# A gated cross-attention and mixture-of-experts layer: contraction rests in the two row halves of the array, third pieces on VectorE, row scatters spread

## The chip, the core and the metric

The kernel runs on one core of a Trainium2 chip. The metric is the time of one execution on the device in microseconds, as the median of several runs. The engines are TensorE (PE; its weight loads are listed apart as PEld), VectorE (DVE), ScalarE (ACT), GpSimd (POOL) and SyncE (SP, which here only starts transfers). Each engine works through its own list in program order, and semaphores order the lists against each other.

## What is computed

2048 tokens of 256 features (16 blocks of 128) and 2048 context tokens of 192 features pass through one layer, in fp32:

```python
# B=16 batches, 128 tokens, D=256; y = ctx_768 with 192 features; 16 heads of 16
q = layernorm(x) @ Wq.T;  k, v = split(y @ Wkv.T)      # contraction over 256, and over 192
a = softmax(where(pad_mask, q*scale @ k.T, -1e9)) @ v
x = x + tanh(g_xattn) * a
h = layernorm(x)
s, e = top_2(h @ w_router)                              # 8 experts, softmax of the two logits
moe = sum_k s_k * ((silu(proj) * gate) @ fc2[e_k]),  proj, gate = split(h @ fc1[e_k])
x = x + tanh(g_ffn) * (moe + (silu(h @ gate_w) * (h @ up_w)) @ down_w)
```

## The kernel before

The 16 blocks are treated as 8 pairs (`G = 8`, pair `g`, half `j`). Attention is a software pipeline: the loop `for s in range(2, G + 2)` is unrolled in every engine's list, and in pass `s` each engine works on several pairs at once: projections of pair `s`, scores of `s-2`, the values product and the residual of `s-3`, the second normalization and the router of `s-4`, places and weights of the expert rows of `s-5`, the scatter of the rows to DRAM of `s-6`. The order inside a pass is written out by hand. After the loop come the last pairs, a table of row places, the shared feed-forward part and 39 expert tiles; the change touches none of these but the order of the scatters.

Projections. The 192 context features lie as two chunks of 96 partitions (`ctx_s`, `wk_s`, `wv_s`). `keys` (line 1336) makes four matmuls of 96 rows, two column halves `c` by two chunks `k`, into bank 5 (`ps_kq`); `values_proj` (line 1374) makes four into bank 6 (`ps_v`). Each fp32 matmul of 256 columns shows as two matmul records in the trace. In pass `s` the PE list is: `queries(s-1)`, `scores(s-2,1,0)`, `max_t(0)`, `values(s-3,1,·)`, `scores(s-2,1,1)`, router, `normed_t(s)`, `keys(s)`, `values_t(1)`, `scores_t(s-2,0,0)`, `max_t(1)`, `values_proj(s)`, `scores_t(s-2,0,1)`, `scores(s-1,0,0)`, and from there the values product, `tokens_t` and the rest up to the next `queries`. `scores` is line 1399, `scores_t` line 1432, the values product line 1448.

Pieces. Scores are made exactly from bf16 pieces. For queries and for keys, ACT copies the product to a first piece (`first`, line 620), DVE subtracts it (`rest`, line 931), ACT copies the rest to a second piece (`second`, line 624), and POOL subtracts that to give the third (`third`, line 523: both inputs and the output in SBUF, 128x512). The pieces are then copied by transfers into `stacks`: six rows for the queries and three for the keys from SP (`stack_q` line 378, `stack_k` line 371), three for the keys from POOL (`stack_k_high`, line 532). SP issues in order, so the last query row waits for the third piece; `scores(s-1,0,0)` waits for all of them.

VectorE's pass is: `maxima(0,0)` (line 937, the maximum over keys of eight heads from PSUM), `places` (1020), `norm2` twice (973, line 980), `maxima(0,1)`, `attended(0)`, `pieces(0)`, `residual(0)`, `maxima(1,0)`, `rest` of the queries, `weights` (1040), `maxima(1,1)`, `logits`, `pieces(1)` (939, its first instruction is line 945), `choice` and `chosen` (991, 1004), `attended(1)`, `rest` of the keys, `residual(1)`. `choice` and `chosen` do work in passes 5, 7 and 9, `places` and `weights` in passes 6 and 8; TensorE may not start `scores(1,1)` before `maxima(1,0)`, nor `scores(0,1)` before `maxima(0,0)`.

GpSimd's pass is: `power2(0)` (line 500, a reciprocal root for the second normalization), `dispatch(s-6)` (line 503: four indirect transfers, line 515), `power2(1)`, `third` of the keys, `stack_k_high(s)`, `third` of the queries.

Ahead of the loop VectorE does `rest` of pair 0's keys and queries, then `stats(4, B)` (line 896: statistics of the 12 remaining blocks, in the loop of line 898), whose root on GpSimd ends in `first_norm(4, B, 3)`; only then `maxima(0,0,0)` follows.

## Time and profile before

| | us |
|---|---|
| median of 3 runs | 336.27 (335.77 to 336.81) |
| the profiled execution | 336.78 |
| its span, first to last instruction | 334.9 |
| mean granted TensorE clock, share of 2.4 GHz | 0.978 |
| TensorE busy | 311.6 (93%) |
| VectorE busy | 245.6 (73%) |
| ScalarE busy | 169.8 (51%) |
| GpSimd busy | 130.1 (39%) |

Times inside the profile are counted in microseconds from the start of the span. The first pass of the loop begins near 23, the last ends near 150; the expert tiles run from 195 to 300. A timeline row gives the start, the duration (of all `xN` instructions of that row together), the engine, the source line, the operation with output and input, and in brackets how long the engine had been idle and what released it. Matmuls overlap: a group's duration runs to the end of its last matmul, while the next group may start before. A row of the windows view gives, for one stretch, the busy time and the number of instructions of PE, PEld, DVE, ACT and POOL, the granted clock as a share of 2.4 GHz, the share of the DMA engines and GB/s. A row of the page's part 6 gives a group of transfers: count, size of one, and the median time from issue to landing.

### The profile page before, as it was taken

The page shows a single profiled execution, that of the slowest core. Times are in us where ns is not written, and L with a number is a line of the kernel's source. Part 1 is how long each engine was busy: PE and PEld are TensorE (multiplying, and loading weights), DVE is VectorE, ACT ScalarE, POOL GpSimd, SP SyncE. Part 2 cuts the span into 40 slices and gives each one's busy share as a digit, 9 for nine tenths or more (in the row PEclk, how much of TensorE's full clock was granted, in tenths as well). Part 3 has the DMA queues.
Part 4 walks back from the last instruction along what each step waited for, and adds up shares of the span by engine and source line. Part 5 has one row for each costly group of instructions (what it writes and reads, how often), then busy time and mean ns, then how long its engine had stood idle before and what let it go on. Part 6 is the DMA issues. An engine that isn't in the chain of part 4 may idle for free.

```text
span 334.9 us, 8077 instructions
## 1 busy us (share of the span) xinstructions
PE 311.6 (93%) x2505; PEld 253.4 (76%) x2505; DVE 245.6 (73%) x728; ACT 169.8 (51%) x322; POOL 130.1 (39%) x151
## 2 busy tenths in 40 slices
PE   8958989999899979998999989999999999999986
PEld 8747767778788865665466768898889889888875
DVE  5567568798989896887679977666666766633795
ACT  2534747677677662546486335445444444424131
POOL 5741323232373826133772065833343334331000
PEclk9998999999999997998799999999999999999999
DMA  7986595765667574310227202233333333203941
GB/s 226 267 226 203 161 242 185 193 186 152 184 177 211 154 208 143 96 68 17 96 96 174 63 20 82 89 109 104 89 110 97 90 84 108 77 16 118 415 159 63
DMA packets 33061, 46.52 MB, mean 139 GB/s; under 512 B 5471, under 2 KB 27107, under 8 KB 32514
## 3 DMA queue, kind: packets, MB, share of 16 engines
q1 hardware_dynamic: 24994, 26.15, 28.1%
q0 software_dynamic: 4320, 10.92, 10.1%
q10 hardware_dynamic: 3712, 8.98, 8.3%
q8 instruction: 22, 0.36, 0.5%
q14 instruction: 13, 0.11, 0.1%
HBM read 21.55 MB, written 12.62 MB: 102 GB/s over the span
## 4 chain that ended last, share of the span: by engine, by line
PE 49%; DVE 22%; issue 10%; DMA 8%; POOL 4%; SPq 3%; ACT 3%; POOLq 0%; DVEq 0%
PE ps L1693 26%; DVE mx L937 3%; DVE x_all L1306 3%; DMA stacks<-work 3%; DVE fc_lo L1149 3%; PE ps L1742 3%; PE ps L1665 2%; PE ps L1359 2%; PE ps L1399 2%; PE ps L1380 2%; POOL dispatched L515 2%; PE ps L1432 2%; SPq L378 2%; PE ps L1524 2%; DMA stacks<-mx_t 2%
## 5 line engine op out<-in xcount | busy, mean ns | idle before, releaser
L571 POOL DMA_INDIRECT expert_rows<-v_s,slot_u x39 | 38.3, 981 | 59.2 <-ACT v_s L841 46.8
L937 DVE TENSOR_REDUCE mx<-ps 128x8 f32<-128x1024 f32 x32 | 39.1, 1222 | 12.6 <-PE ps L1399 11.7
L655 ACT ACTIVATE probs<-ps 128x1024 f32<-128x1024 f32 x32 | 32.6, 1019 | 14.1 <-PE ps L1432 14.1
L1256 DVE TENSOR_TENSOR act<-ps,sil 128x256 f32<-128x256 f32 x39 | 16.6, 425 | 29.4 <-ACT sil L834 29.3
L834 ACT ACTIVATE sil<-ps 128x256 f32<-128x256 f32 x39 | 15.0, 384 | 41.4 <-PE ps L1693 41.2
L1693 PE MATMUL ps<-fc_hi,xs_hi 128*128 x78 | 34.2, 439 | 1.2 <-DVE xs_lo L1237 1.2
L523 POOL TENSOR_TENSOR work<-work 128x512 bf16<-128x512 f32 x16 | 18.5, 1154 | 34.1 <-ACT work L624 33.9
L1693 PE MATMUL ps<-fc_hi,xs_lo 128*128 x78 | 30.8, 394 | 0.0
L1693 PE MATMUL ps<-fc_lo,xs_hi 128*128 x78 | 30.7, 394 | 0.0
L841 ACT ACTIVATE v_s<-ps,wt 128x256 f32<-128x256 f32 x39 | 18.5, 474 | 19.4 <-PE ps L1693 19.4
L1399 PE MATMUL ps<-stacks 96*128 96x128 bf16 x256 | 20.1, 222 | 6.5 <-DVE mx L937 5.7
L1399 PEld LDWEIGHTS ps<-stacks 96*128 96x128 bf16 x256 | 15.8, 99 | 11.1 <-DVE mx L937 7.6
L1693 PE MATMUL ps<-fc_hi,act_hi 128*128 x78 | 22.3, 285 | 0.2 <-DVE act_lo L1267 0.2
L1432 PEld LDWEIGHTS ps<-stacks 99*128 99x128 bf16 x256 | 16.4, 99 | 7.9 <-issue 3.2
L1693 PE MATMUL ps<-fc_lo,act_hi 128*128 x78 | 22.0, 282 | 0.0
L1693 PE MATMUL ps<-fc_hi,act_lo 128*128 x78 | 21.9, 281 | 0.0
L1432 PE MATMUL ps<-stacks 99*128 99x128 bf16 x256 | 20.1, 223 | 1.9 <-DMA stacks<-mx_t 1.2
L500 POOL TENSOR_TENSOR rs<-ve,mhalf 128x1 f32<-128x1 f32 x16 | 9.0, 563 | 27.8 <-DVE ve L970 27.8
L1448 PE MATMUL ps<-probs,v_s 128*32 128x128 f32 x512 | 18.5, 277 | 1.1 <-DVE att L959 0.7
L1265 DVE CAST act_hi<-ps 128x256 fp32r<-128x256 f32 x39 | 16.5, 423 | 3.5 <-PE ps L1742 3.4
L515 POOL DMA_INDIRECT dispatched<-row_s,slot_u x16 | 16.1, 1006 | 7.4 <-issue 4.1
L1267 DVE TENSOR_TENSOR act_lo<-ps,act_hi 128x256 fp32r<-128x256 f32 x39 | 16.6, 424 | 1.3
(217 smaller groups left out, 832.2 us busy)
## 6 DMA issues: line engine op xcount, KB each, us to landing
stacks<-work SPq DMA_DIRECT2D x75, 128.0 KB, 3.7
xs_in<-dispatched SPq DMA_DIRECT2D x39, 129.0 KB, 2.1
fc_s<-in_fc ACTq DMA_DIRECT2D x8, 512.0 KB, 3.6
stacks<-work POOLq DMA_DIRECT2D x18, 128.0 KB, 4.4
fc_s<-in_fc ACTq DMA_DIRECT2D x8, 256.0 KB, 4.2
stacks<-expert_rows SPq DMA_DIRECT2D x2, 1024.0 KB, 5.9
probs<-expert_rows SPq DMA_DIRECT2D x2, 1024.0 KB, 10.0
ctx_s<-in_ctx_t SPq DMA_DIRECT2D x8, 192.0 KB, 3.4
```

The lines of the kernel that those rows point to most:

```text
L515: nc.gpsimd.indirect_dma_start(xs, bass.IndirectOffsetOnAxis(slot_u[:, g, m:m + 1], 0), rows_of[g][:, m, :], None, bounds_check=NULL_ROW + ...
L523: nc.gpsimd.tensor_tensor(out[:, 2, :], rest, out[:, 1, :], ALU.subtract).then_inc(ready, 1)
L571: nc.gpsimd.indirect_dma_start(ys, bass.IndirectOffsetOnAxis(dst_u[:, r:r + 1], 0), y_out[:, r, :], None, bounds_check=2 * T - 1, oob_is_e ...
L655: nc.scalar.activation(probs[:, 2 * j + h], ps_t, ACT.Exp, scale=HD ** -0.5).then_inc(probs_ok[j][h], 1)
L841: nc.scalar.activation(y_out[:, r, :], ps[:, 5 + r % 2, 0:D], ACT.Copy, scale=wt[:, r:r + 1]).then_inc(y_ok, 1)
L937: nc.vector.reduce_max(mx[:, j, 8 * h:8 * h + 8], ps_s, AX_X).then_inc(max_ok[j][h], 1)
L1256: nc.vector.tensor_tensor(act[:, par], ps[:, 2 + par, FI:2 * FI], sil[:, par], ALU.mult).then_inc(act_ok, 1)
L1267: nc.vector.tensor_tensor(act_lo[:, par], whole, act_hi[:, par].bitcast(F32), ALU.subtract).then_inc(actt_ok, 1)
L1399: last = nc.tensor.matmul(ps_s[:, n, :], q_st[at], k_st[at], start=True, stop=True)
L1432: last = nc.tensor.matmul(ps_t[:, n, :], k_st[at], q_st[at], start=True, stop=True)
L1448: last = nc.tensor.matmul(ps_o[row:row + VW, blk:blk + P], v_s[:, g % 2, j, VW * head:VW * head + VW], probs[:, 2 * j + h, n, :], start=Tr ...
L1693: ins = nc.tensor.matmul(out, a, b, start=first and n == 0, stop=last and n == 2)
```

## The change

- The context features become one chunk of 128 partitions and a rest of 64. The host puts the rest twice, in partitions 0 to 63 and again in 64 to 127. The keys read the rest from rows 0 to 63 of the array, the values from rows 64 to 127; `ctx_s`, `wk_s`, `wv_s` and their transfers grow from 96 to 128 partitions.
- On TensorE the full-height matmuls (`keys_main`, `values_main`) are separated from the 64-row ones (`keys_rest`, `values_rest`), which alternate: key, value, key, value, behind `max_t(1)`.
- `third` moves from GpSimd to VectorE: ahead of the loop behind `rest` of pair 0; in the loop, keys behind `norm2`, queries behind `pieces(1)`. `weights` moves from ahead of `maxima(1,1)` to behind that, and `rest` of the keys from ahead of `residual(1)` to behind it.
- ScalarE does `norm1` and the first exponential ahead of `first` of the keys.
- GpSimd issues the four scatters of a pair in parts: two, two, none or one, one, two, around `power2(1)` and `stack_k_high`.

```diff
-            def dispatch(g):
+            def dispatch(g, first, last):
                 u = g // 2 if g < 6 else g - 3
-                if g == units[u][0]:
+                if g == units[u][0] and first == 0:
...
-            third(0, kst, k_rest, k_ok[1], k_pc, k_ok[2])
-            third(0, qst, q_rest, q_ok[1], q_pc, q_ok[2])
             power1(4, B, 3)
-            third(1, kst, k_rest, k_ok[1], k_pc, k_ok[2])
-            third(1, qst, q_rest, q_ok[1], q_pc, q_ok[2])
             for s in range(2, G + 2):
+                early = 2 if s % 2 else 1
                 if live(s - 3):
                     power2(s - 3, 0)
                 if live(s - 6):
-                    dispatch(s - 6)
+                    dispatch(s - 6, 0, early)
                 if live(s - 3):
                     power2(s - 3, 1)
+                if live(s - 6):
+                    dispatch(s - 6, early, 2 * early)
                 if live(s):
-                    third(s, kst, k_rest, k_ok[1], k_pc, k_ok[2])
                     stack_k_high(s)
-                    third(s, qst, q_rest, q_ok[1], q_pc, q_ok[2])
+                if live(s - 6):
+                    dispatch(s - 6, 2 * early, 4)
...
@@ ScalarE, in the loop
+                if live(s) and s > 2:
+                    norm1(s)
+                if live(s - 3):
+                    exp(s - 3, 0, 0)
+                    max_t(s - 3, 1)
                 if live(s - 1):
                     first(s - 1, k_done, kst, k_pc, k_ok[0])
-                if live(s - 3):
-                    max_t(s - 3, 1)
-                    exp(s - 3, 0, 0)
-                if live(s):
+                if s == 2:
                     norm1(s)
@@ VectorE
+            def third(g, taken, rest, second, out, ready):
+                ve.wait_ge(second, g + 1)
+                if g:
+                    ve.wait_ge(taken[(g - 1) % 2], copied(taken, g - 1))
+                nc.vector.tensor_tensor(out[:, 2, :], rest, out[:, 1, :], ALU.subtract).then_inc(ready, 1)
...
             rest(0, ps_q0, q_ok[0], q_pc, q_ok[2], q_rest, qr_ok)
+            third(0, kst, k_rest, k_ok[1], k_pc, k_ok[2])
+            third(0, qst, q_rest, q_ok[1], q_pc, q_ok[2])
             ve.wait_ge(x_rest, 16)
             stats(4, B)
...
                     norm2(s - 4, 1)
+                if live(s - 1):
+                    third(s - 1, kst, k_rest, k_ok[1], k_pc, k_ok[2])
...
-                if live(s - 5):
-                    weights(s - 5)
...
                     pieces(s - 2, 1)
+                if live(s - 1):
+                    third(s - 1, qst, q_rest, q_ok[1], q_pc, q_ok[2])
+                if live(s - 5):
+                    weights(s - 5)
...
+                if live(s - 3):
+                    residual(s - 3, 1)
                 if live(s):
                     rest(s, ps_kq, k_ok[0], k_pc, k_ok[2], k_rest, kr_ok)
-                if live(s - 3):
-                    residual(s - 3, 1)
@@ TensorE
+                for c in range(2):      # keys_main
+                    nc.tensor.matmul(ps_kq[:, TG * c:TG * c + TG], wk_s[:, 0, c, :], ctx_s[:, g % 2, 0, :],
+                                     start=c == 0, stop=False)
+            def keys_rest(g, c):
+                last = nc.tensor.matmul(ps_kq[:, TG * c:TG * c + TG], wk_s[0:HK, 1, c, :], ctx_s[0:HK, g % 2, 1, :],
+                                        start=False, stop=c == 1)
+            def values_rest(g, j):
+                last = nc.tensor.matmul(ps_v[:, D * j:D * j + D], ctx_s[HK:P, g % 2, 1, P * j:P * j + P],
+                                        wv_s[HK:P, 1, :], start=False, stop=j == 1)
...
                     normed_t(s)
-                    keys(s)
+                    keys_main(s)
...
+                if live(s):
+                    values_main(s)
+                if live(s - 2):
                     max_t(s - 2, 1)
                 if live(s):
-                    values_proj(s)
+                    for c in range(2):
+                        keys_rest(s, c)
+                        values_rest(s, c)
```

## Rows read from the trace of the kernel before

**Rows 1.** Windows, pass 7 and pass 8, columns as told above.
```profile
103.20:118.90 15.70, 14.13 (x184) 12.03 (x181) 13.92 (x52) 10.35 (x18) 9.10 (x11) 1.00 0.70 189
118.90:134.00 15.10, 14.06 (x132) 9.94 (x133) 11.56 (x32) 6.75 (x12) 7.95 (x10) 0.89 0.60 180
```

**Rows 2.** Timeline of TensorE in pass 7, from `scores(5,1,1)` to `scores(6,0,0)`.
```profile
107.10 0.62 PE L1399 MATMUL ps<-stacks 96*128 96x128 bf16 x8 [0.29 <-DVE mx L937]
...
108.89 1.89 PE L1346 MATMUL ps<-ctx_s,wk_s 96*128 96x256 f32 x8
110.62 0.60 PE L1457 MATMUL ps<-ident,ot_s 128*128 128x128 f32 x4
...
111.77 1.99 PE L1380 MATMUL ps<-wv_s,ctx_s 96*128 96x256 f32 x8
113.60 0.61 PE L1432 MATMUL ps<-stacks 99*128 99x128 bf16 x8
114.31 0.62 PE L1399 MATMUL ps<-stacks 96*128 96x128 bf16 x8
```

**Rows 3.** Timeline of TensorE, the 32-column values product and what follows it.
```profile
115.20 1.08 PE L1448 MATMUL ps<-probs,v_s 128*32 128x128 f32 x32
116.21 0.62 PE L1432 MATMUL ps<-stacks 99*128 99x128 bf16 x8
```

**Rows 4.** Timeline of VectorE at the end of pass 7.
```profile
109.08 0.49 DVE L945 TENSOR_SCALAR mx_pc<-mx 128x16 bf16<-128x16 f32 x1
...
110.02 0.17 DVE L949 TENSOR_TENSOR mx_pc<-mx_rest,mx_pc 128x16 bf16<-128x16 f32 x1
...
114.19 0.15 DVE L970 TENSOR_SCALAR ve<-mv 128x1 f32<-128x1 f32 x1
114.97 1.23 DVE L937 TENSOR_REDUCE mx<-ps 128x8 f32<-128x1024 f32 x1 [0.62 <-PE ps L1399]
```

**Rows 5.** Timeline of SP, and the page's part 6: query rows into the stacks.
```profile
106.94 3.84 SPq L378 DMA_DIRECT2D stacks<-work  x6
...
stacks<-work SPq DMA_DIRECT2D x75, 128.0 KB, 3.7
```

**Rows 6.** Timeline of GpSimd: two third pieces and a scatter.
```profile
94.56 1.09 POOL L515 DMA_INDIRECT dispatched<-row_s,slot_u  x1 [0.19 <-issue]
...
100.59 1.16 POOL L523 TENSOR_TENSOR work<-work 128x512 bf16<-128x512 f32 x1 [0.48 <-ACT work L624]
...
108.39 1.15 POOL L523 TENSOR_TENSOR work<-work 128x512 bf16<-128x512 f32 x1 [2.69 <-ACT work L624]
```

**Rows 7.** Timeline of VectorE: the same instructions beside a busy GpSimd and without.
```profile
84.32 0.75 DVE L1030 TENSOR_TENSOR slot_p<-oh,slot 128x64 f32<-128x64 f32 x1
...
88.16 0.17 DVE L945 TENSOR_SCALAR mx_pc<-mx 128x16 bf16<-128x16 f32 x1
...
95.23 0.41 DVE L945 TENSOR_SCALAR mx_pc<-mx 128x16 bf16<-128x16 f32 x1
...
100.56 1.66 DVE L980 TENSOR_SCALAR row_h<-x_all,mv,rs 128x256 f32<-128x256 f32 x2
...
118.15 0.73 DVE L980 TENSOR_SCALAR row_s<-x_all,mv,rs 128x256 f32<-128x256 f32 x2 [0.27 <-issue]
...
151.61 0.22 DVE L1030 TENSOR_TENSOR slot_p<-oh,slot 128x64 f32<-128x64 f32 x1
```

**Rows 8.** Timeline of VectorE ahead of the loop.
```profile
13.46 0.69 DVE L931 TENSOR_TENSOR work<-ps,work 128x512 f32<-128x512 f32 x1 [1.18 <-ACT work L620]
14.07 4.01 DVE L898 BATCH_NORM_STATS2 st<-x_all 128x6 f32<-128x256 f32 x12
```

**Rows 9.** Chain that ended last, ahead of the loop: start, us, what.
```profile
3.47 3.96 DMA x_all<-in_x
...
14.19 0.64 ACT work L624
...
22.63 1.24 DVE mx L937
```

More of the change, by code:

```diff
@@ L509, in dispatch @@
                     pool.wait_ge(dup_ok[1], units[u][-1] + 1)
-                for m in range(4):
-                    if (g, m) == (G - 4, 1):
-                        power2(G - 1, 0)
-                    if (g, m) == (G - 3, 0):
-                        power2(G - 1, 1)
+                for m in range(first, last):
                     nc.gpsimd.indirect_dma_start(
@@ L517, in dispatch @@
                         bounds_check=NULL_ROW + P - 1, oob_is_err=False).then_inc(scat[u == 1], 16)
-            def third(g, taken, rest, second, out, ready):
-                pool.wait_ge(second, g + 1)
-                if g:
-                    pool.wait_ge(taken[(g - 1) % 2], copied(taken, g - 1))
-                nc.gpsimd.tensor_tensor(out[:, 2, :], rest, out[:, 1, :], ALU.subtract).then_inc(ready, 1)
             def stack_k_high(g):
@@ L1335, in _, with keys_main @@
         def _(pe):
-            def keys(g):
+            def keys_main(g):
                 if g == 0:
@@ L1344, in keys, with values_main @@
                 for c in range(2):
-                    for k in range(2):
-                        last = nc.tensor.matmul(ps_kq[:, TG * c:TG * c + TG], wk_s[:, k, c, :], ctx_s[:, g % 2, k, :],
-                                                start=k == 0, stop=k == 1)
-                last.then_inc(k_done, 1)
+                    nc.tensor.matmul(ps_kq[:, TG * c:TG * c + TG], wk_s[:, 0, c, :], ctx_s[:, g % 2, 0, :],
[3 more added lines that the diff above has]
+                                        start=False, stop=c == 1)
+                if c:
+                    last.then_inc(k_done, 1)
+            def values_main(g):
+                if g == 0:
+                    pe.wait_ge(wv_in, 16)
+                pe.wait_ge(xnt_ok, g + 1)
+                for j in range(2):
+                    nc.tensor.matmul(ps_v[:, D * j:D * j + D], ctx_s[:, g % 2, 0, P * j:P * j + P], wv_s[:, 0, :],
+                                     start=j == 0, stop=False)
+            def values_rest(g, j):
+                last = nc.tensor.matmul(ps_v[:, D * j:D * j + D], ctx_s[HK:P, g % 2, 1, P * j:P * j + P],
+                                        wv_s[HK:P, 1, :], start=False, stop=j == 1)
+                if j:
+                    last.then_inc(v_done, 1)
             def queries(g):
@@ L1372, in normed_t @@
                 last.then_inc(xnt_done, 1)
-            def values_proj(g):
-                if g == 0:
-                    pe.wait_ge(wv_in, 16)
-                pe.wait_ge(xnt_ok, g + 1)
-                for j in range(2):
-                    for k in range(2):
-                        last = nc.tensor.matmul(ps_v[:, D * j:D * j + D], ctx_s[:, g % 2, k, P * j:P * j + P],
-                                                wv_s[:, k, :], start=k == 0, stop=k == 1)
-                last.then_inc(v_done, 1)
             def scores(g, j, h):
@@ L1565, in _ @@
             normed_t(0)
-            keys(0)
+            keys_main(0)
+            for c in range(2):
+                keys_rest(0, c)
             queries(0)
-            keys(1)
-            values_proj(0)
+            keys_main(1)
+            values_main(0)
+            for c in range(2):
+                keys_rest(1, c)
+                values_rest(0, c)
             normed_t(1)
-            values_proj(1)
+            values_main(1)
+            for j in range(2):
+                values_rest(1, j)
             scores(0, 0, 0)
```

29 lines of the change are left out of this document (17 added, 12 removed).

## The prediction, made before the changed kernel was run

> **What bounds the kernel now.** I read the windows first, by pass of the loop, because the page's shares mix the loop with the expert tiles, which the change doesn't touch. Pass 7 takes 15.7 us, with TensorE busy for 14.13 and VectorE for 13.92 [rows 1]; ScalarE and GpSimd have a third or more free. So two engines are nearly full and hand work to each other, and a saving on one counts only as far as the other, and the transfers between them, can follow. I then followed pass 7 in the timelines. I call U the start of `scores(5,1,1)`, 107.10, and M the start of the next `maxima(0,0)`, 114.97 [rows 2, 4].
>
> From M to U VectorE leads: both scores groups in between wait for its maxima, and U itself does, "0.29 <-DVE mx" [rows 2]. From U to M, 7.87 us, TensorE leads: it runs 6.50 us of matmuls to `scores_t(0,1)` at 113.60, reaches `scores(6,0,0)` at 114.31, and VectorE, ready at 114.19+0.15 = 114.34, waits 0.62 for it [rows 2, 4]. A third limit lies close behind in the same stretch: SP issues six query rows from 106.94 in 3.84 us, the last from about 110.1, and the median such transfer lands 3.7 after its issue, so at 113.8, half a microsecond before `scores(6,0,0)` [rows 2, 5].
>
> **TensorE's part.** Keys and values take 110.62-108.89 = 1.73 and 113.60-111.77 = 1.83, 3.56 together [rows 2]. Afterwards the full-height halves take half of 1.73 each, 1.73 in all. Each of the four 64-row matmuls is 0.43 long alone, two passes of 0.22. No row shows two matmuls in different row halves at once. The nearest is the 32-column product, where column groups run side by side: 32 records in 1.08 us, 0.03 each, where the four full-width transposes at 110.62 take 0.60, 0.15 each [rows 2, 3]. For switching, the group behind the 32-column product starts 1.01 after it, 0.07 before its end, where the group behind the keys starts 1.89-1.73 = 0.16 before their end [rows 2, 3]: 0.1 is lost on leaving, and I allow the same on entering, 0.2. From below: if the halves pair fully and switching is free, the rests take 0.86, and the saving is 3.56-2.59 = 0.97. From above: if nothing overlaps the total is 3.66, a loss of 0.1. I take the middle that program order gives: key, value, key, value start in order, each in two passes, so only the second pass of one lies beside the first of the next; that is five of them, 1.08, and with the 0.2 the total is 3.0. The saving is 0.55 a pass of the loop, nearer to the overlap that rows 3 show than to none.
>
> The Trainium skill (TensorEngine Tiling (Array Packing), Key Properties) says that changing the tiling mode drains the engine, which speaks against this change, since each pass now enters and leaves one more mode. The trace agrees at the one place it shows, the 0.1 above; by a drain of a whole latency, 0.16 at either end, the sum would be 0.1 a pass worse.
>
> **What lets the 0.55 through.** Six passes, 2 to 7, project keys and values.
>
> In passes 5 and 7 VectorE also picks the top two. It is ready for M at 114.34 now. The third piece of the queries adds 0.61, the distance of a 128x512 subtraction to its successor, 14.07-13.46 [rows 8]. What it gets back: `pieces(1)` began with an instruction of 0.49 that takes 0.17 where GpSimd is idle, and ended when GpSimd's third piece (108.39 to 109.54) did, so 0.32 goes [rows 4, 6, 7]. Ready becomes 114.63, and M can come only 114.97-114.63 = 0.34 sooner.
>
> In pass 6 `weights` no longer stands before `maxima(1,1)` but where VectorE had time; TensorE's 0.55 comes through.
>
> In passes 2 to 4 I count nothing, because of the last query row. Its third piece came from GpSimd at 109.54, before SP reached it at 110.1. Now it follows `pieces(1)`, whose last instruction ended at 110.19; less 0.32 and plus 0.69 it ends at 110.56 [rows 4, 8]. So the last row is issued 0.4 later, and at the median lands at 114.3, no sooner than `scores(6,0,0)` starts now. Landings range widely and the weights of the feed-forward part are loaded in the early passes, so there I let the transfer hold (0.4 lost to 0.55 gained in each), and in passes 5 to 7, without these loads, TensorE or VectorE. Behind that SP wait stand only the next row of maxima and the key rows, which are not late today.
>
> ScalarE's new order costs nothing: it is busy for 10.35 of 15.7 [rows 1], and `norm1` fills its wait for `scores_t(0,0)`. `weights` behind the third piece frees the first scatter later; on GpSimd `power2(1)` is queued behind that, and it waits for `residual(1)`, at the pass's end, in any case.
>
> From U to M: 0.34+0.55+0.34 = 1.2 gained.
>
> **From M to U.** The third piece of the keys adds 0.61 to VectorE's leading stretch. Against it, the two normalizations took 1.66 beside GpSimd's third piece of 100.59 and 0.73 without [rows 7]: 0.93 goes in passes 5 and 7, a gain of 0.32 each. In passes 6 and 8 the slot product falls from 0.75 to 0.22 [rows 7], a loss of 0.08 each. In passes 2 to 4 I count nothing (0.6 lost to 0.3 gained in pass 4, the first with normalizations). Together 0.5 gained. The piece waits for ScalarE's second key piece, which ScalarE reaches behind one exponential while VectorE does maxima and normalizations; I count no wait. If it came, `maxima(0,1)` and with it `scores(1,0)` are queued behind.
>
> Scatters hold VectorE too: the 0.41 instruction at 95.23 ended with the scatter of 94.56 [rows 6, 7], 0.24 more than alone. They now reach into the normalizations, the slots and the last `weights`. Between none hit (0) and six (1.5) I take 0.4 lost.
>
> **Ahead of the loop.** Here the change costs. The 12 statistics start at 14.07 [rows 8] and lead, through GpSimd's root, to the first maxima at 22.63, all in the chain [rows 9]. Now two third pieces go ahead of them: the first ends VectorE's share at 14.68, the second waits for ScalarE's second piece, 14.19+0.64 = 14.83, and the statistics start at 15.44, 1.37 later. GpSimd's root waits for VectorE there, so nothing hides it. Also `wk`, `wv` and the context of pair 0 grow by a third, 192 KB more, issued before the second pair's blocks, whose transfer of 3.96 us begins the chain [rows 9]; the whole queue ahead of it is some 1.3 MB, so 0 to 15% of 3.96, or 0 to 0.6. I take 0.3. Lost: 1.7.
>
> **The sum.** 1.2+0.5-0.4-1.7 = -0.4: slower by 0.4. The profiled execution took 336.78 for a span of 334.9, 0.5 above the median of 336.27; a difference of the span carries over to the median, so 336.7, rounded to 336.6: no change, as 0.3%, 1.0 us, is about what a measurement of this kernel can tell. Its own range is 335.4 to 337.9.
>
> **Rivals.** *The saving gets through.* If transfers land well under the median and the halves pair fully, 0.55 to 0.97, say 0.75, passes in 2, 3, 4 and 6, with 0.34 in 5 and 7: 3.7, plus 0.5, less 1.4 at the start and 0.2 for scatters: 2.6 faster, 333.7. For it: TensorE's wait for query rows is small in this profile. Against it: the landing computed above.
>
> *The halves don't pair*, so the change does not do what it says: four 64-row matmuls in a line. U to M then loses 0.1 in six passes, 0.6, and the sum is 0.5-0.6-0.4-1.7 = -2.2: 338.5. For it: no row of this trace shows row halves at once. Against it: column groups do run at once. It decides where the pairing falls below about one pass in four.
>
> *The clock falls once more*, the rival on the slow side that needs no fault in the sum. In pass 8 the granted clock averages 0.89 over 15.1 us, that is 3.3 us at the lower of the two levels, 1.2 GHz, and some 1.7 us lost [rows 1]; TensorE had been idle for 1.0 of that stretch. A TensorE with 0.55 less to do in passes where VectorE or a transfer leads waits more, and also waits 1.4 longer ahead of the first maxima. From one more such fall on, 336.6+1.7 = 338.3. Against it: pass 7 idles 1.6 of 15.7 at full clock.
>
> **Chances.** Forecast 0.38, saving gets through 0.36, halves don't pair 0.10, clock 0.16. The forecast's middle (0.31) and the faint end of the faster case (0.03) put 0.34 within 0.3%; 0.33 of the faster case and 0.02 of the forecast fall below, 0.35; the rest, 0.31, above. Signs are mixed, so the range reaches to both sides: 333.0 to 339.2; the likeliest case's own stands above.
>
> **What would show it.** Key and value rests: their records in pairs with starts nearly equal and a stretch of 1.0 to 1.3, or, if not paired, 1.7 or more. VectorE's third pieces at 0.69 and no wait of its own for GpSimd in `pieces(1)` and the normalizations. `scores(·,0,0)` released by "DMA stacks<-work" in passes 2 to 4. First maxima at 24 to 24.6 instead of 22.63. A mean granted clock below that of the run before would speak for the last rival. The prediction is wrong if the start costs nothing, or if passes 3 to 7 together shorten by more than 3 us.

## The result and the profile after

The changed kernel takes 342.96 us, median of ten runs, beside 336.31 for the kernel before: ratio 1.021, 95% interval 1.0174 to 1.0245. Timed a second time it took 341.60 beside 336.31, ratio 1.0137 (1.0091 to 1.0184). It is slower by 5 to 7 us where I had forecast no change. Its profiled execution took 345.13 for a span of 343.2, at the upper end of its runs (341.45 to 345.13), so the rows below show some 2 us more than the median. The medians here count every execution, the ratios leave out those more than 1.5% above the fastest of their kernel, and the profiles of e3, e4, e5, m4 and n1 each caught one of these.

I cut the loop at the starts of the `queries` groups in TensorE's timeline, the first line of a pass. The first number is the start of `queries(1)`; then come the lengths of passes 2 to 7, and last what is left from `queries(7)` to the end of the span. (Rows 1 end pass 7 at 118.90; `queries(7)` starts at 119.89, so the table's pass is 1 us longer.) The other kernels of the table come in the experiments.

| kernel | start | 2 | 3 | 4 | 5 | 6 | 7 | behind |
|---|---|---|---|---|---|---|---|---|
| before | 24.73 | 14.45 | 16.25 | 15.73 | 16.34 | 15.73 | 16.66 | 215.0 |
| changed | 27.42 | 15.42 | 17.55 | 16.56 | 15.78 | 15.33 | 20.97 | 214.2 |
| changed, second profile | 26.93 | 15.05 | 17.11 | 15.43 | 16.35 | 15.33 | 21.64 | 213.9 |
| scatters alone | 26.13 | 15.51 | 15.94 | 16.04 | 16.34 | 15.79 | 21.80 | 214.5 |
| halves alone | 25.55 | 15.44 | 18.70 | 15.27 | 16.18 | 15.23 | 16.52 | 214.2 |
| halves alone, second profile | 26.18 | 15.50 | 15.74 | 15.80 | 16.17 | 15.23 | 16.53 | 212.6 |
| thirds alone | 26.28 | 21.44 | 15.33 | 15.91 | 16.47 | 16.64 | 16.39 | 212.5 |
| changed, scatters as before | 26.72 | 14.44 | 15.73 | 15.84 | 16.11 | 16.63 | 16.22 | 215.7 |
| changed, odd passes' scatters as before | 26.74 | 15.49 | 15.59 | 15.41 | 15.88 | 15.32 | 16.56 | 215.5 |
| loop thirds, weights in the old place | 24.92 | 15.56 | 21.28 | 14.97 | 16.00 | 15.49 | 16.47 | 215.0 |

Of the 8.3 us that the two first spans differ by, 2.7 are there before pass 2, 3.1 come in passes 2 to 4, 1.0 is given back in 5 and 6, 4.3 are lost in pass 7, and 0.8 is given back behind it. Beside the start it is pass 7 that stands out in both profiles of the changed kernel. The windows of its passes 3, 6 and 7, columns as in rows 1:

```profile
42.84:60.39 17.55, 15.08 (x174) 11.33 (x171) 12.29 (x31) 10.21 (x16) 2.81 (x5) 0.90 0.69 182
...
92.73:108.06 15.33, 14.04 (x181) 11.41 (x179) 13.97 (x38) 11.31 (x19) 4.86 (x7) 1.00 0.64 176
108.06:129.03 20.97, 15.35 (x196) 12.65 (x193) 16.03 (x55) 10.49 (x18) 9.25 (x11) 0.96 0.65 188
```

Neither TensorE nor VectorE is full in pass 7 any more, 15.35 and 16.03 of 20.97, and the granted clock is 0.96 over it. Pass 3 has a clock of 0.90, to which I come back. Where TensorE rests, its timeline shows:

```profile
116.26 1.08 PE L1367 MATMUL ps<-wv_s,ctx_s 128*128 128x256 f32 x4
117.27 0.24 PE L1432 MATMUL ps<-ident_b,mx_pc 128*48 128x128 bf16 x1
117.44 0.48 PE L1357 MATMUL ps<-ctx_s,wk_s 64*128 64x256 f32 x1
117.44 0.48 PE L1372 MATMUL ps<-wv_s,ctx_s 64*128 64x256 f32 x1
117.76 0.38 PE L1357 MATMUL ps<-ctx_s,wk_s 64*128 64x256 f32 x1
117.76 0.38 PE L1372 MATMUL ps<-wv_s,ctx_s 64*128 64x256 f32 x1
117.97 0.38 PE L1357 MATMUL ps<-ctx_s,wk_s 64*128 64x256 f32 x1
117.98 0.38 PE L1372 MATMUL ps<-wv_s,ctx_s 64*128 64x256 f32 x1
...
118.50 0.62 PE L1449 MATMUL ps<-stacks 99*128 99x128 bf16 x8
119.47 0.62 PE L1416 MATMUL ps<-stacks 96*128 96x128 bf16 x8 [0.34 <-DMA stacks<-work]
...
122.27 0.61 PE L1474 MATMUL ps<-ident,ot_s 128*128 128x128 f32 x4
127.29 1.08 PE L1489 MATMUL ps<-ident,row_s 128*128 128x128 f32 x4 [4.42 <-DVE row_s L981]
```

Two things are to be seen. The row halves run side by side: key rest (L1357) and value rest (L1372) start in the same 10 ns, and the four pairs take from 117.44 to 118.50. And `tokens_t` (L1489), at the end of the pass, waits 4.42 us for L981, which is `norm2`. VectorE's timeline says what that waited for:

```profile
126.46 0.73 DVE L981 TENSOR_SCALAR row_s<-x_all,mv,rs 128x256 f32<-128x256 f32 x2 [3.99 <-DMA dispatched<-row_s,slot_u]
```

It waited for the landing of a row scatter. GpSimd's timeline has the scatter and the reciprocal root (L500) ahead of it:

```profile
113.96 1.03 POOL L511 DMA_INDIRECT dispatched<-row_s,slot_u  x1 [0.19 <-issue]
115.30 1.34 POOL L511 DMA_INDIRECT dispatched<-row_s,slot_u  x1 [0.30 <-issue]
119.56 0.56 POOL L500 TENSOR_TENSOR rs<-ve,mhalf 128x1 f32<-128x1 f32 x1 [2.92 <-DVE ve L971]
120.31 1.02 POOL L511 DMA_INDIRECT dispatched<-row_s,slot_u  x1 [0.19 <-issue]
121.64 0.98 POOL L511 DMA_INDIRECT dispatched<-row_s,slot_u  x1 [0.30 <-issue]
```

and the chain of waits runs through the last of them (start, us, what):

```profile
121.64 4.72 DMA dispatched<-row_s,slot_u
...
126.46 0.42 DVE row_s L981
...
127.29 1.08 PE ps L1489 x4
```

So in pass 7 the last two scatters of pair 1 are queued behind `power2(4,1)`, which waits until 119.56 for the residual of the pass's end. They are issued at 120.31 and 121.64, and the last lands 4.72 later. `norm2(4)` writes the normalized rows of pair 4 where those of pair 0 lay; its line says `ve.wait_ge(scat[0], 64 * 2)`, all eight scatters of pairs 0 and 1, which raise one semaphore. (Pair 1's rows lie beside pair 0's and are not overwritten until `norm2(5)`. Whether a semaphore for each pair would take the wait away was not tried.) In the kernel before the four scatters were issued back to back from 110.24, ahead of `power2(4,1)`:

```profile
114.20 0.97 POOL L515 DMA_INDIRECT dispatched<-row_s,slot_u  x1 [0.30 <-issue]
115.18 0.59 POOL L500 TENSOR_TENSOR rs<-ve,mhalf 128x1 f32<-128x1 f32 x1
```

There the four landed 3.0 to 3.7 after issue, so the last at 117.2 or later, and `norm2(4)` began at 118.15 [rows 7]. The wait was met with less than 1 us to spare.

Ahead of the loop VectorE's timeline answers to rows 8:

```profile
8.75 0.75 DVE L892 BATCH_NORM_STATS2 st<-x_all 128x6 f32<-128x256 f32 x2 [1.15 <-DMA x_all<-in_x]
...
15.29 1.47 DVE L932 TENSOR_TENSOR work<-work 128x512 bf16<-128x512 f32 x2
16.68 4.01 DVE L892 BATCH_NORM_STATS2 st<-x_all 128x6 f32<-128x256 f32 x12
...
25.31 1.22 DVE L938 TENSOR_REDUCE mx<-ps 128x8 f32<-128x1024 f32 x1 [0.20 <-DVE er_f L1084]
```

The two third pieces take 16.68-15.29 = 1.39 in front of the twelve statistics, and the second x load came 1.3 later than its 3.47+3.96 = 7.43 of rows 9. The first maxima are 2.7 late in this profile. Not all of that need be the change's: in the profile of e3 below, whose start is that of the kernel before, they come at 24.02, 1.4 late.

### The profile page after: what moved, and what is told of

It is laid out like the page before. It is cut to its first block, busy times and chain, and to the rows that moved or that the text cites. A ratio compares the mean times of both kernels' runs of the same rounds, so it can differ in the third digit from the quotient of the medians.

```text
span 343.2 us, 8079 instructions
## 1 busy us (share of the span) xinstructions
PE 309.1 (90%) x2505; PEld 247.3 (72%) x2505; DVE 248.4 (72%) x744; ACT 170.4 (50%) x322; POOL 112.6 (33%) x135
## 3 DMA queue, kind: packets, MB, share of 16 engines
q1 hardware_dynamic: 25538, 26.74, 27.7%
## 4 chain that ended last, share of the span: by engine, by line
PE 46%; DVE 24%; DMA 11%; issue 9%; POOL 5%; ACT 4%; SPq 1%; DVEq 0%; POOLq 0%; ACTq 0%
PE ps L1722 24%; DVE mx L938 4%; DMA stacks<-mx_t 4%; POOL dispatched L511 3%; PE ps L1386 3%; DVE x_all L1313 3%; DVE fc_lo L1156 3%; PE ps L1771 2%; PE ps L1694 2%; PE ps L1416 2%; DMA expert_rows<-v_s,slot_u 2%; PE ps L1449 2%; PE ps L1541 2%; DMA x_all<-in_x 2%; PE ps L1357 1%
## 5 line engine op out<-in xcount | busy, mean ns | idle before, releaser
L522 POOL DMA_DIRECT2D stacks<-work x18 | 9.8, 551 | 49.4 <-PE ps L1449 49.4
L500 POOL TENSOR_TENSOR rs<-ve,mhalf 128x1 f32<-128x1 f32 x16 | 9.0, 562 | 39.1 <-DVE ve L971 39.0
L925 DVE TENSOR_TENSOR work<-ps,work 128x512 f32<-128x512 f32 x16 | 11.0, 687 | 12.8 <-ACT work L612 12.8
```

## Experiments: the parts one by one

The theory after this reading: about 4 us from the scatters in pass 7, 1.4 from the third pieces ahead of the loop, about 1 from the larger loads, something in passes 2 to 4, and a gain of half a microsecond each in passes 5 and 6. The rival of each point stands in the expectations. "As before" means the kernel before; `e`, `k`, `m` and `n` name the runs.

**The scatters alone (e3)**, put into the kernel before:

```diff
+                early = 2 if s % 2 else 1
                 if live(s - 3):
                     power2(s - 3, 0)
                 if live(s - 6):
-                    dispatch(s - 6)
+                    dispatch(s - 6, 0, early)
                 if live(s - 3):
                     power2(s - 3, 1)
+                if live(s - 6):
+                    dispatch(s - 6, early, 2 * early)
```

with the rest of a pair's scatters behind `stack_k_high(s)`.

> The kernel before with the spread scatters alone; third pieces stay on GpSimd, no row halves. Theory of the late landing: norm2 of pair 4 waits for DMA here too, and the time rises by 3 to 5 us, from 336.3 to about 340. Rival (the scatters were harmless and only the rest of the change loses): 336 to 337. If it is above 341, the third pieces on GpSimd between the scatters delay them more than in the changed kernel.

Measured: 341.21 beside 335.71, ratio 1.0137 (1.0084 to 1.0189). Pass 7 takes 21.80, and the row is there again:

```profile
124.98 0.73 DVE L985 TENSOR_SCALAR row_s<-x_all,mv,rs 128x256 f32<-128x256 f32 x2 [3.75 <-DMA dispatched<-row_s,slot_u]
```

By the ratio the scatters alone cost about 4.6 us, as the theory says; here the rest of the change is absent.

**The scatters taken back out of the change (e1).**

```diff
                 if live(s - 6):
-                    dispatch(s - 6, 0, early)
+                    dispatch(s - 6, 0, 4)
                 if live(s - 3):
                     power2(s - 3, 1)
```

and the other two calls are left out.

> The changed kernel with one edit: GpSimd issues all four row scatters of a pair between power2(s-3,0) and power2(s-3,1), as in the kernel before. Theory (the spread scatters make norm2 of pair 4 wait for the last scatters of pair 1, which land at 126.4 us in the trace of the changed kernel, and pass 7 takes 20.97 us between its queries where the pass ahead took 15.33): that stretch falls back to 16.5 us, and the time falls by about 4 us, from 343 to 339. Rival (the pass is long because the granted clock fell to 0.89 there for another reason, or TensorE's work is late anyway): 342 to 343, and the stretch stays at 20 us or more.

Measured: 341.29 beside 335.71, ratio 1.0169 (1.0112 to 1.0227). Pass 7 falls from 20.97 to 16.22 as expected, but the time hardly falls, and the expectation of 339 missed. The table shows a part of the reason: pass 6 now takes 16.63 instead of 15.33. In the whole change the spread scatters gave something in pass 6.

**What that was (m3).** Only the odd passes issue all four scatters early; the even ones stay spread.

```diff
-                early = 2 if s % 2 else 1
+                early = 4 if s % 2 else 1
```

(the later calls then issue what is left).

> The changed kernel with the scatters of odd passes issued all four ahead of power2(s-3,1) as before, those of even passes spread as in the change. Theory (the spread is worth 1.3 us in pass 6, where the weights come later on VectorE and four scatters in a row hold back power2(3,1), and costs 4.5 us in pass 7): pass 6 takes 15.3 us, pass 7 16.2, and the time is 3 to 4.5 us below the changed kernel, 338 to 339.5. Rival (pass 7 is long whichever of its scatters are late): pass 7 stays at 20 us.

Measured: 340.58 beside 336.00, ratio 1.0114 (1.0033 to 1.0196). Both passes are short now, 15.32 and 16.56, and `norm2(4)` waits for nothing:

```profile
119.24 0.73 DVE L981 TENSOR_SCALAR row_s<-x_all,mv,rs 128x256 f32<-128x256 f32 x2
```

The passes are as the theory has them; the median stays 1 to 2 us above what it gave, with a wide interval.

**The third pieces alone (e5)**, put into the kernel before, with the weights behind the queries' one as in the change.

```diff
+            third(0, kst, k_rest, k_ok[1], k_pc, k_ok[2])
+            third(0, qst, q_rest, q_ok[1], q_pc, q_ok[2])
             ve.wait_ge(x_rest, 16)
             stats(4, B)
...
                     pieces(s - 2, 1)
+                if live(s - 1):
+                    third(s - 1, qst, q_rest, q_ok[1], q_pc, q_ok[2])
+                if live(s - 5):
+                    weights(s - 5)
```

> The kernel before with the third pieces on VectorE alone (and the weights behind them); 96-row loads, no halves, scatters as before. Theory: 1.4 us are lost ahead of the loop, where two third pieces of 0.69 us stand in front of the twelve statistics; in the loop their 0.69 us is about paid back by the locked instructions that get faster: 336.5 to 338. Rival (VectorE is the bound in each pass and each third piece is in its way): 7 passes by 0.6 us more, 340 or above. Other rival (the freed GpSimd lets VectorE run ahead): 334 to 335.5.

Measured: 338.31 beside 335.71, ratio 1.0074 (1.0037 to 1.0110); just above the theory's range and below the rival's 340. (Its "locked instructions" are those that rows 7 show longer beside a busy GpSimd.) Pass 6 takes 16.64. Pass 2 of this profile, 21.44, ran at a granted clock of 0.56 behind a rest of 4.12 ahead of `scores(0,0,1)`; no other profile has this, so it is not put down to the change.

**The third pieces of pairs 1 to 7 alone (n1).** The two of pair 0 stay on GpSimd and `weights` goes back ahead of the fourth maxima.

> The kernel before with the third pieces of pairs 1 to 7 on VectorE and nothing else: those of pair 0 stay on GpSimd, and the weights stay in their old place on VectorE, ahead of the fourth maxima. Theory (of the 2.6 us that the third pieces alone cost, the start has 1.4 and the weights that move behind the third piece of the queries 0.9, by holding back the scatters and power2(3,1) in pass 6): pass 6 takes 15.3 to 15.8 us and the time is 335 to 336.5, that of the kernel before. Rival (the third pieces are in VectorE's way in each pass): 338 or above.

Measured: 336.24 beside 336.42, ratio 1.0022 (0.9988 to 1.0055): no difference that can be measured. In the loop the third pieces cost nothing that shows; what e5 lost lies, as far as these two ratios can tell, in the start and the place of the weights. For the weights, GpSimd's timelines of pass 6, first e5 (pass from 95.43), the first scatter and `power2(3,1)`:

```profile
105.05 1.08 POOL L515 DMA_INDIRECT dispatched<-row_s,slot_u  x1 [5.72 <-DVE row_s L1049]
...
110.02 0.58 POOL L500 TENSOR_TENSOR rs<-ve,mhalf 128x1 f32<-128x1 f32 x1
```

then n1 (pass from 92.73):

```profile
99.50 1.09 POOL L515 DMA_INDIRECT dispatched<-row_s,slot_u  x1 [2.89 <-DVE row_s L1055]
...
105.22 0.58 POOL L500 TENSOR_TENSOR rs<-ve,mhalf 128x1 f32<-128x1 f32 x1
```

From the pass's start the first scatter comes after 9.62 and 6.77, `power2(3,1)` behind four scatters in a row after 14.59 and 12.49, and the passes take 16.64 and 15.49. That is what the spread scatters repaired in pass 6: the changed kernel's first scatter comes as late as e5's, after 9.64, but with one scatter ahead of it `power2(3,1)` comes after 11.07.

**The row halves alone (e4, and unaltered once more m2)**: loads of 128 rows, the keys' and values' matmuls as in the change, ScalarE's order and the residual's place with them; third pieces and scatters as before.

> The kernel before with the row halves alone (loads of 128 rows, keys_main, values_main, the paired rests, and the order of ScalarE and of the residual that goes with them); third pieces on GpSimd and scatters as before. Theory: the larger loads put back the second x load by 1.3 us at the start, passes 2 to 4 lose up to 2 us where keys_rest and values_rest stand behind the wait for the maxima's rows, and passes 5 to 7 gain 0.5 us each: 336 to 338.5. Rival A (the halves are a gain wherever TensorE is the bound, and the losses of passes 2 to 4 belong to the third pieces): 333.5 to 335. Rival B (switching between whole array and halves costs more than it saves): above 339.

> The row halves alone, unaltered, once more. If the 18.7 us of pass 2 in its first profile belong to it, this profile has 18 us or more there and the median is about 338; if they are chance, 15.6 to 16.2 us there, and a median of 334 to 336 says that the halves by themselves gain.

(Where the quotations of m2, m1 and n2 say pass 2, they mean pass 3 in the code's counting, the stretch behind `queries(2)`.) Measured: e4 337.89 beside 335.71, ratio 1.0045 (1.0001 to 1.0089); m2 336.78 beside 336.00, ratio 1.0015 (0.9972 to 1.0058). By themselves the halves give nothing that can be measured, although passes 5 and 6 are 0.2 and 0.5 shorter in both profiles. The two profiles differ in pass 3, 18.70 and 15.74, and what differs is the landing of the first maxima's rows, which SP's timeline has issued at 43.88 and 44.58. In e4 they come after 6.6, and TensorE rests ahead of `scores_t(1,0,0)`:

```profile
50.48 0.83 PE L1443 MATMUL ps<-stacks 99*128 99x128 bf16 x8 [2.55 <-DMA stacks<-mx_t]
51.11 2.02 PE L1361 MATMUL ps<-wv_s,ctx_s 128*128 128x256 f32 x4
```

in m2 after 5.1:

```profile
49.66 0.62 PE L1443 MATMUL ps<-stacks 99*128 99x128 bf16 x8 [1.03 <-DMA stacks<-mx_t]
```

Behind the rest of 2.55 the four records of L1361 take 2.02, where their like take 1.08 above; the granted clock of that pass is 0.91. The changed kernel's own pass 3 is of the same kind, with a rest of 1.77 and a clock of 0.90. Against it the window of pass 3 in e1, whose rest is 1.00:

```profile
41.16:56.89 15.73, 13.46 (x174) 10.57 (x171) 12.31 (x31) 10.21 (x16) 2.81 (x5) 1.00 0.76 203
```

The same work keeps TensorE busy for 13.46 here and for 15.08 there [the window of 42.84 above], and the pass is 1.8 longer. Among the 13 profiles with the halves in the change's order, pass 3 takes 15.6 to 15.7 at a clock of 1.00 in six, 17.1 to 17.6 at 0.90 in three (both of the changed kernel, and n2), and 18.7 to 19.4 in four. Of the five with the old keys (m1 aside) one has it, n1: rest 2.51, pass 21.28. In these five the rest was 0.8 to 1.0 but for n1; with the halves it was never under 1.0, since TensorE is through the keys up to 0.9 sooner and their second half now stands behind the wait. That the halves make the fall more frequent, 7 of 13 against 1 of 5, is likely by this, but not settled by so few: without e3, e4, e5, m4 and n1 it is 5 of 11 against none of 2. The times of all executions leave it open too. Over 337.5 us took 7 of 9 of the halves alone against 2 of 20 of the kernel before in e4's group, but 4 of 12 against 6 of 23 in m2's.

**The larger loads alone (m1)**: 128 rows loaded, all eight matmuls in the old places, two of each group now on 128 rows and two on 64, alternating.

```diff
                     for k in range(2):
+                        rows = (P, HK)[k]
-                        last = nc.tensor.matmul(ps_kq[...], wk_s[:, k, c, :], ctx_s[:, g % 2, k, :], ...
+                        last = nc.tensor.matmul(ps_kq[...], wk_s[0:rows, k, c, :], ctx_s[0:rows, g % 2, k, :], ...
```

> The kernel before with the loads of the changed one alone: 128 rows of context and weights, the last 64 features twice, and the same eight matmuls each for keys and values in the old places (the second four on 64 rows, not side by side). Theory of the loads (a third more bytes put back the x load at the start and the transfers of passes 2 and 3): 337 to 338.5, as the row halves alone took, and the maxima's rows of pass 2 take 6.5 us or more from issue to the scores behind them. Rival (the loads are harmless, and the halves lose by the place of the rests): 335.5 to 336.5, with those rows at 5.2 to 5.4 us as in the kernel before.

Measured: 345.46 beside 336.00, ratio 1.0268 (1.0205 to 1.0331). Both theories missed, because the edit had a cost of its own. TensorE's timeline of pass 3:

```profile
49.36 2.48 PE L1347 MATMUL ps<-ctx_s,wk_s 128*128 128x256 f32 x8
51.77 0.66 PE L1459 MATMUL ps<-ident,ot_s 128*128 128x128 f32 x4
```

Eight records that took 1.73 to the next group [rows 2] take 51.77-49.36 = 2.41, 0.68 more. Each matmul is two records, so they change height three times within the group and once at its end: 0.17 us a change. Two groups in each of the passes 2 to 7 make 8.2 us, and the four groups ahead of them add to it; measured are 9.5. On the loads the run says one thing only: its rows of maxima land 5.3 after issue (47.30 to 52.62), so larger loads alone need not delay them.

## Experiments: the start and the clock

**The first third pieces on GpSimd (e2), the second x load ahead of the context (e6), each in the changed kernel.**

> The changed kernel with one edit: the two third pieces of pair 0 stay on GpSimd, which rests then; those of the other pairs stay on VectorE. Theory (1.4 us of third pieces stand ahead of the twelve statistics, and TensorE rests for 2.5 us between scores(0,0,0) and scores(0,0,1) behind them): that rest becomes 1.1 us, TensorE spends less time at the lower clock after it, and the time falls by 1.4 to 3 us. Rival (the start is hidden by what follows): within 0.5 us of the changed kernel.

> The changed kernel with one edit: SyncE issues the second x load ahead of the first context load instead of behind the values' weights. Theory (the larger loads hold back that load, 5.27 us from issue to landing where it took 3.96): it lands by 7 us instead of 8.7, the statistics of pair 1 start 1.3 us earlier, and the time falls by 0.5 to 1.3 us, since the third pieces stand in the way of the rest. Rival (the keys of pair 0 wait for the context then): nothing, or up to 1 us slower.

Measured beside 336.31, and beside 341.60 for the changed kernel in the same group: e2 341.47, ratio 1.0133 (1.0069 to 1.0198); e6 342.86, ratio 1.0205 (1.0159 to 1.0252). Neither gives anything, so both theories missed. In e2 the rest between the first two scores does shrink from 2.53 to 1.32 as expected, and pass 7 still takes 20.94. (In e6 it takes 19.08: there `norm2(4)` started 3.5 after the last scatter's issue, in the other profiles with late scatters 4.8 to 5.9.) In e6 the statistics of pair 1 do start at 7.94 instead of 8.75, but `queries(0)` starts at 11.72 instead of 11.29, since the context comes later, and nothing is left of it. (The unaltered kernel of this group:)

> The changed kernel unaltered, once more, so that the edits of this group stand beside it on one chip and its profile can be laid beside a second one. All theories: 341.5 to 345. Theory of the late scatters: pass 7 takes 19 us or more between its queries here too. Theory of chance (that pass was long in the one profile only): 17 us or less.

**Three edits together (e7)**: e1, e2 and e6 in one kernel.

> The changed kernel with three edits: scatters as before, the third pieces of pair 0 on GpSimd, the second x load ahead of the context. Theory (the three losses add up, and the row halves then bring their 0.5 us in passes 5 to 7): 335 to 337.5 where the kernel before takes 336. Rival (row halves and third pieces lose in the loop as well): 339 or above. If it is below 334, the halves bring more than the loop's three passes.

Measured: 338.61 beside 336.31, ratio 1.0052 (1.0014 to 1.0090), between the theory and the rival. Passes 6 and 7 take 16.64 and 16.61. Together the edits bring back 3 us of the 5.3 of this group, which neither e1 nor e2 did alone. **m4**, m3 with the first third pieces on GpSimd:

> The same with the third pieces of pair 0 on GpSimd as well. Theory (the start then loses 1.4 us less than in the run beside it): 336.5 to 338. Rival (passes 2 and 3 wait for transfers that come no sooner): as the run beside it, 338 to 339.5.

gave 337.91 beside 336.00, ratio 1.0067 (1.0030 to 1.0104). By the medians the first third pieces are worth 2.7 here, where pass 7 doesn't wait for the scatters, and nothing in e2, where it does; the intervals of m3 and m4 overlap, so this is a hint and no more.

**A clock kept up ahead of the loop**: small matmuls of ones into an unused bank in TensorE's rests there, in the kernel before (k1), the changed one (k2) and e1 (k3).

```diff
             scores(0, 0, 0)
+            keep(40)
             scores(0, 0, 1)
```

> The kernel before with 64 more small bf16 matmuls of ones into an unused bank, put into the rests of TensorE ahead of the loop (14 before normed_t(1), 10 behind it, 40 behind scores(0,0,0)). They compute nothing that is read. Theory (the clock falls to its lower level behind those rests, and pair 1's queries take 3.0 us where the others take 1.95): the granted clock stays at 1.00 from 10 to 40 us and the time falls by 1 to 2 us, to about 334.5. Rival (VectorE sets the pace there whatever the clock): no change, 336.

> The changed kernel with such matmuls in its longer rests ahead of the loop (24, 10, 16 and 40). Theory (about half of the loss is the lower clock after those rests, since the mean granted clock of its runs is 0.955 to 0.975 where the kernel before has 0.974 to 0.995): 2 to 4 us faster than the changed kernel, 338 to 340; pass 7 stays at 20 us. Rival (the clock is a symptom: whoever waits there waits anyway): within 0.7 us of the changed kernel, 341.5 to 343.

> The same matmuls, and the four scatters of a pair issued as in the kernel before. Theory of the late scatters: 3.5 to 4.5 us faster than the changed kernel with the matmuls alone, 335 to 336.5. If it is less than 2 us faster, what pass 7 loses is given back behind it.

Measured beside 336.02: k1 336.02, ratio 1.0019 (0.9986 to 1.0051); k2 344.31, ratio 1.0272 (1.0227 to 1.0316); k3 340.77, ratio 1.0160 (1.0116 to 1.0204). The windows show that the clock was kept, first the changed kernel's, then k2's:

```profile
25.00:40.00 15.00, 11.49 (x93) 9.04 (x97) 9.15 (x18) 8.05 (x15) 0.00 (x0) 0.78 0.62 179
```

```profile
25.00:40.00 15.00, 12.38 (x147) 9.78 (x145) 11.74 (x20) 9.11 (x16) 0.00 (x0) 1.00 0.69 197
40.00:60.00 20.00, 16.25 (x177) 12.55 (x177) 13.37 (x35) 11.42 (x18) 3.46 (x7) 0.91 0.71 182
```

At 1.00 from 10 to 40 us neither kernel is faster; k2 lies above even its rival's 343, and k3 above its theory. k2 begins pass 3 at 39.76, three microseconds sooner than the changed kernel's 42.84, and then meets the transfers: its maxima's rows take 7.1 (42.66 to 49.76), TensorE rests 3.05, and the clock falls there instead. A higher clock ahead of the loop is worth nothing that shows, then; where it falls in pass 3 it costs, and a TensorE that comes sooner rests longer there. k3 against k2, the same rests filled in both, is the cleanest price of the scatters inside the change: 3.5 us, as that theory had it.

**All that looked useful (k4)**: e7, the small matmuls, and in passes 2 to 4 `values_main` and both rests ahead of `scores_t(·,0,0)`.

> The changed kernel with the scatters as before, the third pieces of pair 0 on GpSimd, the second x load ahead of the context, the small matmuls (24, 10, 16 and 18), and in passes 2 to 4 the values' first part and both rests ahead of scores_t(·,0,0), where TensorE waits 1 to 2.6 us for the maxima's rows. Theory: the row halves save about 0.6 us in each of the passes 2 to 7 and the start costs nothing more: 332 to 334, faster than the kernel before. Rival (passes 2 to 4 end on the transfers anyway): 334.5 to 336.

Measured: 340.05 beside 336.02, ratio 1.0114 (1.0062 to 1.0167). That is above the theory and the rival. The wait for the maxima's rows is gone from TensorE's timeline, but passes 2 to 4 take 15.73, 17.15 and 15.90, the first two at a granted clock of 0.89 and 0.90. That what fills the rest stands in the way of what the rows release is a guess.

**The change with its three losses out (n2)**: halves, loop thirds on VectorE, weights and scatters as before.

> The same with the row halves: the changed kernel with scatters as before, the third pieces of pair 0 on GpSimd and the weights in their old place. Theory (with the three losses taken out, what is left are the passes 5 to 7, of which each is 0.3 to 0.5 us shorter): 334.5 to 336. Rival (late transfers in pass 2 take it back): 336 to 338.

Measured: 339.87 beside 336.42, ratio 1.0072 (1.0020 to 1.0125), above the theory and the rival. Passes 5 to 7 take 16.53, 15.32 and 16.11, but in the profile pass 3 takes 17.40, at a clock of 0.90 behind a rest of 1.62. No version ran faster than the kernel before.

## Why the prediction was wrong, step by step

**The scatters: the step that failed.** The sum had 0.4 for them, between 0 and 1.5, for instructions of VectorE that run beside a scatter. It moved them past `power2` and asked only whom a scatter slows while it is issued, not who waits for it to land. The wait was in the code, the rows of pair 4 lie in pair 0's buffer, and the prediction's own words would have found it: GpSimd's `power2(1)` waits "for `residual(1)`, at the pass's end, in any case", so whatever is moved behind it is issued at the pass's end, and `norm2` is the first thing of the next. None of its signs of being wrong looked there. The price: 4.2 to 5.1 us in pass 7 in five of the six profiles with late scatters (2.4 in e6), of which about 1 may be given back behind it (214.2 and 213.9 against 215.0, though that stretch varies from 212.5 to 216.2 without late scatters). By time it is 4.6 us by e3's ratio and 3.5 by k3 against k2.

**The third pieces and weights.** The step "it waits for `residual(1)`, at the pass's end, in any case" fails where four scatters stand ahead of it: e5's `power2(3,1)` came at once after the last scatter, and pass 6 was 1.15 longer than n1's. In the changed kernel the spread hides that (pass 6 15.33), so it was not missing from the sum, but the prediction had not seen that two parts of the change belong together. The rest of the step held: the pieces take 0.69 (L932), and n1 shows no loss from them in the loop.

**The halves.** The saving is right, in part by luck. I took 3.0 for keys and values, between 2.6 and 3.7. After: keys' first part 0.87 (1.03 less the 0.16 by which groups overlap), values' 1.01 (116.26 to 117.27), the pairs 1.06, together 2.9 of 3.56; the saving is 0.6 where I took 0.55. They pair fully, which I gave as the bound from below, not by the second pass only: four pairs alone are 0.86 where I took 1.08. Entering and leaving cost 0.2, as allowed: the first pair takes 0.32 and the last 0.31 to what follows, the others 0.21. Against that, the full-height parts take 1.88 where I took 1.73. The rival of unpaired halves is out.

**Passes.** 5 and 6 together became 0.96 shorter in the first profile (0.56 and 0.40), where the terms gave 0.66 and 0.47; in the second profile only pass 6 did. Passes 2 to 4 were put at nothing because a transfer holds them. A transfer does: in pass 2 of the first profile rows of the stacks hold `scores(·,0,0)` by 0.76, as forecast, but in passes 3 and 4 the maxima's rows hold `scores_t(·,0,0)` by 1.77 and 1.40. The prediction had called these rows "not late today", though the kernel before rests for them in pass 3:

```profile
47.45 0.62 PE L1432 MATMUL ps<-stacks 99*128 99x128 bf16 x8 [0.98 <-DMA stacks<-mx_t]
```

What TensorE saves ahead of them can become rest and, where the clock falls behind the rest, a loss. In pass 7, where TensorE or VectorE was to lead, `scores(·,0,0)` waits 0.34 for a transfer too (119.47).

**The start.** I gave 1.7, 1.37 for the third pieces and 0.3 for the loads. In the first profile it was 2.7, 1.4 and 1.3, but the same start varies by more than 1 us between profiles. The first maxima come at 25.31, 24.82, 24.61 (e1) and 24.63 (m3) with the new start, at 22.63, 24.02 (e3) and 22.81 (n1) with the old one: 1.7 later by the means, as forecast. The second x load takes 3.96 to 4.56 in the five profiles with 96 rows and 4.34 to 6.05 in the twelve with 128 in the same order, 0.5 more by the medians, within the 0 to 0.6 that I gave. So the start held; what it is worth in time is left open by e2 (nothing, beside the late scatters) and m4 (up to 2.7).

**The rivals.** "The saving gets through" is out: no kernel with the halves is faster, and in e4 and k2 TensorE rests 2.55 and 3.05 in pass 3, where it rests 0.98 in the kernel before. "The clock falls once more" was right in mechanism, a TensorE with less to do "in passes where VectorE or a transfer leads waits more", and nearly in price: it gave 1.7, and pass 3 has 1.8 between e1 and the changed kernel. I gave it 0.16; the clock of pass 3 fell so in both profiles of the changed kernel. It is not the largest term, though, and its other place, the start, gives nothing back at a full clock (k1, k2). (In the sum, 336.27 and 0.4 are 336.7, not 336.6; nothing hangs on it.)

**What adds up.** Alone, the parts cost 1.4% (scatters), 0.7% (thirds with their weights) and 0.2 to 0.5% (halves), 2.4% together, about what the whole change cost when first timed (2.1%), and more than the second time (1.4%). e1 and m3, each without the long pass 7, lie 5.6 and 4.6 us above the kernel before in the median, while their profiles say 2.5 and 1.6. In both profiles the clock of pass 3 stays up. Executions in which it falls would fill the gap, but only one of each kernel was profiled, so that stays open, and with it most of the 1.7 and 1.1% that these two kernels still lose.

## What to carry to other kernels

When a DMA is moved past another instruction on its queue, list who waits for its landing, not only who is slowed by its issue: the buffer it reads from has a next writer, and that writer's wait is in the code even where the profile shows none of it. A wait that a profile doesn't show has slack, and the slack is found by landing time against the next writer's start: here less than 1 us, while the last scatter was issued 2.6 later in its pass (10.97 behind the first `queries` before, 13.58 after) and took another 1.0 to 1.7 longer to land. TensorE time that is saved ahead of a wait for a transfer can become rest, and behind such a rest the clock fell in 7 of the 13 profiles with the halves.

## What the runs showed of the hardware

- Matmuls in the two row halves of the array, 64x256 against 128 columns in f32, start within 10 ns of each other; four pairs of records take 1.06 us where eight records of 96 rows in a line take 1.73.
- Alternating between 128 and 64 rows without pairing costs 0.17 us a change (m1, 0.68 for four), 9.5 us in the kernel. The Trainium skill (TensorEngine Tiling (Array Packing), Key Properties) says that a change of tiling mode drains the engine; the direction agrees, and the price in m1 is about the 0.16 that the prediction had weighed for a drain. In the changed kernel it is 0.1 at either end of the pairs.
- An indirect scatter of 128 rows landed 4.72 us after its issue at 121.64, of which GpSimd was busy for 0.98; in e3 `norm2` started 5.9 after the last issue. The four of pass 7 in the kernel before landed 3.0 to 3.7 after theirs.
- TensorE rested for 2.4 to 3.5 us ahead of the same `scores_t` in pass 3 of five profiles (e4, k2, k3, m4, n1), and the pass had a granted clock of 0.76 to 0.91 in all, as in two with 1.6 and 1.8 (0.90); with rests of 0.8 to 1.4 the clock stayed at 1.00 through pass 3 in all but one, the changed kernel's second profile, with 1.33 and 0.90 over the pass. In k4, where the rest is filled, it was 0.90 all the same.
